# Three attentions of an eight-layer kernel: another order of the V products, of x and Q, of the normalisation and of the drains

**Profiler page.** How to read it: one execution, slowest core, us unless ns; L and a number is a source line. 1 busy time by engine, 2 the same in 40 slices (tenths; PEclk the granted TensorE clock), 3 DMA queues, 4 the chain that set the end, 5 groups by cost and what they waited for, 6 DMA issues and landing times.

```text
span 479.0 us, 8948 instructions
## 1 busy us (share of the span) xinstructions
PE 383.2 (80%) x2970; PEld 243.6 (51%) x2970; DVE 290.8 (61%) x821; ACT 216.0 (45%) x440; POOL 186.5 (39%) x342
## 2 busy tenths in 40 slices
PE   6898868789778867764979967689999878867965
PEld 5455544455445546324978423435545545545343
DVE  3476755265776654579852767755244576675863
ACT  2355544244345541584314764144333345543666
POOL 3455542316555425408020165442336555534000
PEclk9999988789999998976898988568999999998987
DMA  6840000000000000000000000000000000000001
GB/s 177 215 102 3 1 1 1 0 1 1 2 0 3 2 2 1 0 1 0 1 1 1 1 1 1 1 0 1 0 2 1 0 2 3 2 1 0 0 2 44
DMA packets 16792, 6.95 MB, mean 15 GB/s; under 512 B 8025, under 2 KB 16622, under 8 KB 16750
## 3 DMA queue, kind: packets, MB, share of 16 engines
q1 hardware_dynamic: 16750, 6.41, 5.4%
HBM read 5.88 MB, written 0.52 MB: 13 GB/s over the span
## 4 chain that ended last, share of the span: by engine, by line
PE 42%; DVE 15%; issue 10%; ACT 8%; POOL 5%; POOLq 0%; DVEq 0%; ACTq 0%
PE bank_nat L2020 5%; PE bank_nat L2021 5%; PE bank L1880 4%; PE bank_skq L2044 3%; PE bank L2094 3%; PE bank_nat L1861 3%; PE bank L2044 3%; PE bank_nat L1835 2%; POOL h_rstd L621 1%; PE bank_skq L2033 1%; ACT arena L740 1%; DVE xn L1090 1%; DVE arena L1252 1%; PE bank L1823 1%; PE bank L1904 1%
## 5 line engine op out<-in xcount | busy, mean ns | idle before, releaser
L1519 DVE TENSOR_REDUCE q_tok_max<-bank_nat 128x8 f32<-128x1024 f32 x48 | 56.4, 1217 | 9.4 <-PE bank_nat L1835 9.3
L580 POOL TENSOR_TENSOR arena<-arena 128x512 f32<-128x512 f32 x24 | 32.2, 1345 | 52.8 <-DVE arena L1662 31.2
L1662 DVE TENSOR_TENSOR arena<-arena,bank_nat 128x512 f32<-128x512 f32 x24 | 16.5, 687 | 47.5 <-ACT arena L828 42.8
L828 ACT ACTIVATE arena<-bank_nat 128x512 f32<-128x512 f32 x28 | 16.7, 595 | 49.0 <-PE bank_nat L2021 49.0
L2020 PE MATMUL bank_nat<-xn_group_feat,w_gate 128*128 128x512 f32 x56 | 36.3, 736 | 0.0
L1835 PE MATMUL bank_nat<-arena,q_feat 32*128 32x512 f32 x192 | 28.3, 658 | 8.3 <-ACT arena L740 4.6
L1880 PE MATMUL bank<-arena,v_placed 128*32 128x128 f32 x768 | 28.0, 290 | 7.4 <-ACT o_feat L752 6.4
L2021 PE MATMUL bank_nat<-xn_group_feat,w_up 128*128 128x512 f32 x56 | 32.5, 666 | 0.0
L1554 DVE TENSOR_TENSOR x_res<-x_res,bank 128x128 f32<-128x128 f32 x24 | 6.9, 288 | 38.0 <-PE bank L1904 27.2
L740 ACT ACTIVATE arena<-bank_nat 128x1024 f32<-128x1024 f32 x24 | 24.6, 1024 | 10.9 <-PE bank_skq L1861 9.6
L1861 PE MATMUL bank_nat<-arena 32*128 32x256 f32 x192 | 28.1, 411 | 1.3 <-DVE q_tok_max L1519 1.3
(11 more groups left out here) (349 smaller groups left out, 969.8 us busy)
## 6 DMA issues: line engine op xcount, KB each, us to landing
x_res<-in_x_dram SPq DMA_DIRECT2D x2, 256.0 KB, 3.0
ctx_tok<-in_ctx_dram SPq DMA_DIRECT2D x2, 256.0 KB, 3.4
t_nat<-in_L_ffn_w_dram SPq DMA_DIRECT2D x2, 256.0 KB
w_gate<-in_L_ffn_Wg_dram SPq DMA_DIRECT2D x1, 512.0 KB, 4.2
w_up<-in_L_ffn_Wu_dram SPq DMA_DIRECT2D x1, 512.0 KB, 5.2
w_down<-in_L_ffn_Wd_dram SPq DMA_DIRECT2D x1, 512.0 KB, 4.5
w_gate<-in_L_ffn_w_gate_dram SPq DMA_DIRECT2D x1, 256.0 KB, 3.2
w_up<-in_L_ffn_w_up_dram SPq DMA_DIRECT2D x1, 256.0 KB, 3.5
```

Of the source, the lines that this page charges most:

```text
L580: g.tensor_tensor(H[:, Q % 2, :], HU[:, r % 2, :], WB[:, r % 2, :], ALU.mult).then_inc(S["h_ready"], 1)
L1519: v.tensor_reduce(top, sc, AX.X, ALU.max).then_inc(S["max_ready"], 1)
```

**Starting point.**

| | before |
|---|---|
| time, median of 3 runs | 480.54 us (480.0 to 481.04) |
| profiled execution, its own time | 481.53 us |
| profiled execution, span | 479.0 us |
| mean granted TensorE clock | 0.911 of full speed |
| TensorE busy | 383.2 us (80%) |
| VectorE busy | 290.8 us (61%) |
| ScalarE busy | 216.0 us (45%) |
| GpSimd busy | 186.5 us (39%) |

**Computes.**

```python
# x: (8, 128, 128), ctx: (8, 128, 128); 16 heads of 8; each layer adds to x
def attention(q, ctx, Wq, Wk, Wv, Wo):          # biases in the first, an output bias in the third
    Q = (q @ Wq.T).reshape(B, S, 16, 8).transpose(0, 2, 1, 3)
    K = (ctx @ Wk.T).reshape(B, S, 16, 8).transpose(0, 2, 1, 3)
    V = (ctx @ Wv.T).reshape(B, S, 16, 8).transpose(0, 2, 1, 3)
    p = softmax(Q @ K.transpose(0, 1, 3, 2) / sqrt(8), axis=-1)
    return (p @ V).transpose(0, 2, 1, 3).reshape(B, S, 128) @ Wo.T

x = x + attention(layernorm(x), ctx, ...)       # attention 0
x = x + moe(layernorm(x), ...)                  # 8 experts, 6 used, and a shared one
x = x + attention(layernorm(x), ctx, ...)       # attention 1
x = x + quantised_ffn(layernorm(x), ...)        # scales from the largest value of all tokens
x = x + recurrent(layernorm(x), ctx, ctx, ...)  # gated matrix form, 8 heads
x = x + moe(layernorm(x), ...)                  # 16 experts, 2 used, and a shared one
x = x + attention(layernorm(x), ctx, ...)       # attention 2
x = x + ternary_ffn(layernorm(x), ...)          # integer activations, ternary weights, a convolution
```

**Modification.** TensorE's body: x of T+3 and Q of T+2 now follow the scores, ahead of the turn of the output of T-2. The V products wait for the division of the output before (`o_normed`), and no longer for the copy of its turned form (`ot_evac`); for the last tile they wait for one add less. VectorE's body: from the second tile on x is normalised four tiles ahead and behind the row maxima, and the statistics of T-3 follow these too. Drains: the V products of tile 7 come right behind the turn of tile 6's output; the router and the first gate and up products come behind them, the output product of tile 6 later, and the second gate and up products behind the turn of the raw output. The weight turns of the quantised layer move from the second attention's drain into that layer, in place of 14 products of the identity that filled a wait; those of the ternary layer move ahead of the output product of tile 6. In the third attention the integers of the first half of x are made behind the statistics of tile 6 and no longer in the last body. ScalarE's and VectorE's lists in the drains follow this order.

```diff
--- before.py
+++ after.py
@@ -789,16 +789,16 @@
                         evac(flat(KT[:, 0, 4:8]), bias=bqk[:, 1:2])
                     all_tiles(body)
                     ot(Tile(6))
+                    oraw(Tile(7))
                     if beside:
                         beside.router_exp(0)
                         beside.silu(0)
-                    oraw(Tile(7))
+                        beside.silu(1)
+                    ot(Tile(7))
                     if beside:
-                        beside.silu(1)
                         beside.wt(0)
                     if a == 1:
                         setup_quantised()
-                    ot(Tile(7))
                     if a == 2:
                         setup_ternary()
                         s.activation(warm[:, 3:4], warm[:, 0:1], ACT.Silu)
@@ -1547,7 +1547,7 @@
                 def add(T, off=0):
                     n = NT * a + T.t + off
                     dve.wait_ge(S["y_done"], C + n + 1)
-                    if off:
+                    if T.t + off < NT - 1:
                         dve.wait_ge(S["back_done"], C + n + 2)
                     if a != 1:
                         dve.wait_ge(S["xb_ready"], C + NT * (a // 2) + T.t + off + 1)
@@ -1563,14 +1563,16 @@
                         norm_o(T, -2)
                     if T.last:
                         next_norm()
-                    if T.has(-3):
-                        new_stats(T, -3)
-                    if T.has(3):
+                    if T.t < 2:
                         norm_x(T, 3)
                     if T.has(1):
                         row_max(T, 1)
                     if a > 0 and T.first:
                         stats_group(layer, 1)
+                    if T.has(4) and not T.first:
+                        norm_x(T, 4)
+                    if T.has(-3):
+                        new_stats(T, -3)
                     if T.has(-2):
                         add(T, -2)
 
@@ -1583,18 +1585,20 @@
                     row_max(Tile(0))
                     last_add()
 
-                def run(next_norm, next_layer=None):
+                def run(next_norm, next_layer=None, last_layer=None):
                     all_tiles(lambda T: body(T, next_norm))
                     norm_o(Tile(6))
                     new_stats(Tile(5))
                     if next_layer:
                         next_layer()
-                    add(Tile(6))
-                    new_stats(Tile(6))
                     if beside:
                         beside.router(0)
                         beside.gate_up(0)
+                    add(Tile(6))
                     norm_o(Tile(7))
+                    new_stats(Tile(6))
+                    if last_layer:
+                        last_layer()
                     if beside:
                         beside.gate_up(1)
                     add(Tile(7))
@@ -1702,17 +1706,13 @@
             v.tensor_tensor(bo[:, 0, :], bo[:, 0, :], MY[:, 0:P], ALU.add).then_inc(dve_const, 1)
             begin0(lambda: None)
 
-            def first_ints():
-                ternary_norm(0)
-                ternary_ints(0)
-
             att0(lambda: moe0.norm_group(0))
             moe0.run(first1, begin1)
             att1(lambda: quantised_norm(0, 4), lambda: quantised_norm(4, NT - 2))
             quantised()
             recurrent(lambda: moe1.norm_group(0), lambda: moe1.router(0))
             moe1.run(first2, begin2)
-            att2(first_ints)
+            att2(lambda: ternary_norm(0), None, lambda: ternary_ints(0))
             ternary()
 
 
@@ -1868,12 +1868,11 @@
                     pe.wait_ge(S["exp_done"], C + 2 * n + r + 1)
                     if r == 0:
                         pe.wait_ge(S["v_ready"], C + n + 1)
-                        pe.wait_ge(S["ot_evac"], C + n)
+                        pe.wait_ge(S["o_normed"], C + n)
                         if a == 0 and T.t + off == 0:
                             pe.wait_ge(su_evac, 7)
                         else:
-                            last_out = T.t + off if T.t + off == NT - 1 else max(T.t + off - 1, 0)
-                            pe.wait_ge(x_new, NT * ATT[a] + last_out)
+                            pe.wait_ge(x_new, NT * ATT[a] + max(T.t + off - 1, 0))
                     for i in range(2):
                         for c in range(4):
                             w = 128 * i + 32 * c
@@ -1908,15 +1907,15 @@
                         scores(T, 1)
                     if a == 0 and T.first:
                         setup_v(0, 0)
+                    if T.has(3):
+                        xt(T, 3)
+                    if T.has(2):
+                        q(T, 2)
                     if T.has(-2):
                         ot(T, -2)
-                    if T.has(3):
-                        xt(T, 3)
                     if T.has(-1):
                         pv(T, 0, -1)
                         pv(T, 1, -1)
-                    if T.has(2):
-                        q(T, 2)
                     shifted(T)
                     if T.last and beside:
                         pe.wait_ge(S["qz_ready"], C + 2 * NT * (a + 1))
@@ -1957,25 +1956,21 @@
                     turn(Tile(0))
                     all_tiles(body)
                     ot(Tile(6))
-                    if beside:
-                        pe.wait_ge(S["exp_done"], C + 2 * NT * (a + 1))
-                        beside.router(0)
-                    y(Tile(6))
-                    if beside:
-                        beside.gate_up(0)
                     T = Tile(7)
                     pv(T, 0)
                     pv(T, 1)
                     if beside:
-                        beside.gate_up(1)
-                    if a == 1:
-                        setup_quantised()
+                        beside.router(0)
+                        beside.gate_up(0)
                     if a == 2:
                         setup_ternary()
+                    y(Tile(6))
                     back(T)
                     if beside:
+                        beside.gate_up(1)
+                    ot(T)
+                    if beside:
                         beside.weights_t(0)
-                    ot(T)
                     y(T)
                 return first, run
 
@@ -2114,7 +2109,7 @@
                     mm(MK[:, 0:P], colmax[:, stage:stage + 1].to_broadcast([P, P]), ident[:, :], start=True,
                        stop=True).then_inc(S["q_spread"], 1)
 
-                keep_warm(PT[1], 14)
+                setup_quantised()
                 spread(0)
                 keep_warm(PT[1], 6)
                 for gq in range(2):
```

**After the run.** New time over old: 0.9695, so faster.

| | before | after |
|---|---|---|
| time, median (lowest to highest) | 480.27 us (478.43 to 481.04) | 468.93 us (462.95 to 470.7) |
| profiled execution, span | 479.0 us | 461.2 us |
| TensorE busy | 383.2 us | 376.0 us |
| mean granted TensorE clock | 0.911 | 0.894 |

The kernel became faster: ratio 0.9695, 95% interval 0.9597 to 0.9792, which is 14.6 us of 480.27.

What follows compares the result with a forecast made beforehand. The prediction took TensorE to be close to full inside an attention. Bodies 7, second drain 2.5 and third drain 0.5 us sum to 10 of 480.5, giving 470.5 us, range 467 to 476.

Steps and rivals of the forecast that it cites:

- 7 us on the bodies: Attention bodies: closing TensorE's second rest takes away 8.6 us, counted as 7 since a little returns as waits for ScalarE or VectorE.
- 3 us on the drains: Drains behind the attentions: 2.5 us in the second, 0.5 in the third, 0 in the first.
- second rest: TensorE's idle behind the turn of the output two tiles back: 0.24 us for x, 0.56 for the copy in last tiles.
- nine such waits for x: Bodies: 0.24 us each until VectorE has normalised x, three tiles in each attention.
- the move of x and Q: Bodies: x and Q right behind the scores, x normalised a tile earlier, to remove nine times 0.24 us.
- the sum of the rests: Three attentions: 6.4 us of waits for the copy and nine times 0.24 us for x, together 8.6 us.
- The 2.5 us of the second drain: Second attention's drain: V products no longer behind the sixth output's add, weight turns replace idle-filling products; 2.5 us gained.
- The first drain: First attention's drain: last V products precede the router, one chain's gain is the other's loss; 0 us.
- The third: Third attention's drain: integer steps now precede the last add; no more than 0.5 us gained, a guess.
- The way to the other side: Statistics behind row maxima and the first attention's longer drain queue hold TensorE back, its clock falls: 483 us; slower 0.05.

**Why the prediction was too cautious.**

The prediction put 7 us on the bodies, 3 us on the drains, and 470.5 us on the whole. The kernel became 14.6 us faster by the ratio, 465.6 us, below the range of 467 to 476. By the medians of all runs it gained 11.3 us, and 13.4 when it was measured a second time. The direction was right, the sizes of two terms were not: the bodies brought nearly twice their 7 us, and of the drains' 3 us the medians show about 1. As far as that holds, it is luck that the total came as near as it did, since the two misses go opposite ways.

**The main cause is the bodies.** With the new order of the bodies alone, and the old drains, the kernel took 470.14 us against 482.5 (ratio 0.9737); the whole change came to 469.15 beside it (ratio 0.9697). By the ratios that is 12.7 of 14.6 us. The six bodies from the scores of tile 3 (tiles are counted from 0) to the turn of tile 6's output went from 37.95, 35.46 and 35.54 us in the three attentions to 32.30, 31.65 and 31.66: 13.3 us together. Of these, 8.1 us are idle time that the trace of the kernel before names, 6.4 for the copy and 1.6 for x; 2.3 are the place of Q, as the same bodies show with Q alone put back (33.09, 32.40 and 32.38 us); and 1.6, an estimate from what the last stretch of the first and of the second attention lost (2.46 and 0.87 us), are a fall of the clock that did not come again. The remaining 1.3 us no run measured by itself; what the waits cost beyond their idle time is in it, less some 0.9 of new waits for the row maxima.

**That the V products' wait for the copy, and x's wait for VectorE, cost TensorE its second rest** was right, though the prediction counted nine such waits for x where the trace has six. With the wait for the copy alone taken out the kernel took 473.05 us against 481.78, and the same bodies lost 3.38, 2.14 and 2.25 us, 7.8 together. This is more than the 6.4 us of waits on the page, and the surplus lies in the first attention: before, the V products of its last body (those of tile 6) took 1.60 us at a granted clock near 0.6, and with the wait gone that stretch ran at 1.00. With the new order and the old wait the same fell on the third attention's last body: 1.94 us for its V products, behind a wait of 0.56. Such a fall stands in three of the nine attentions that were profiled with the old wait, and in none of the fifteen without it.

**That the move of x and Q is worth only the rest that it fills, and a rest only the idle time that the trace names,** is the step that failed. The prediction counted 0.24 us in three bodies of each attention for the move, put the place of Q at nothing, and took 1.6 us off the sum of the rests. The body went from 5.99 to 5.28 us, and 0.47 of that is no wait in the trace.

Of it, 0.20 is the place of Q: the two Q products take 0.44 us right behind the turn of x and took 0.64 behind the V products. With Q put back behind the V products, and no wait put back, the body was 5.47 us and Q took 0.64 again. The Trainium skill, page TensorEngine Tiling (Array Packing), section Key Properties, states that a change of the tiling mode drains TensorE; the trace agrees, with 0.33 us from the first Q product's start to the second's behind the V products and 0.22 behind the turn of x. Scores and V products use quarters of the array (32x128 and 128x32 in the trace). Before, a body left the quarters three times (turned output and x, Q, output product), now twice.

The other 0.27 went with the waits. Without a rest the turned output and the turn of x take 0.37 us together, in either order, as the products overlap (the first lasts 0.33 us and the second starts 0.17 behind it); with the rest they took 0.89. In the kernel with only the wait for the copy taken out, two bodies of one attention show the price of the rest for x alone: 5.47 us where x was ready, and 5.92 where TensorE rested 0.24 us for it. So that rest cost 0.45.

**Neither half brings it alone.** The prediction added the waits for the copy and for x as if each were worth its own row. With the new order and the old wait the kernel took 480.76 us against 481.78, within its noise: the copy, which the turn of x had partly covered before, then lay open ahead of the V products, 0.84 us from the turned output to them against 0.21 without the wait. With the wait gone and the old order, a body whose x was late still rested 0.24 us and took 5.92. In the six bodies of the second attention the order alone brought 0.41, the wait alone 2.14, and both 3.81 us. In the first attention the two sum to 5.58 of 5.65, since neither alone had the fall of the clock there; in its four bodies ahead of that the order alone brought 0.66, the wait alone 1.07, and both 3.19.

**The 2.5 us of the second drain** were there and were given back. The last add came 1.8 us sooner by the two traces (5.72 us behind the turn of tile 6's output instead of 7.53). But the weight turns came into the quantised layer in place of 14 filling products. Its first 21 us, measured on two kernels that differ in drains alone, ran at a granted clock of 0.60 instead of 0.92, and the fourth of its five largest values was handed on 50.56 us behind that turn instead of 50.29. The lower clock stands in all four profiles with the new drains (0.60 to 0.70) and in none of the four with the old (0.92 to 1.00). The prediction treated the filling products as free to lose. That the weight turns alone caused the lower clock wasn't tried: the drain ahead of them also grew emptier.

**The first drain** was put at zero. The first trace after seems to say 4.4 us for the stage behind it, but the same kernel profiled again took 3.5 us more there, and the new drains alone took 52.19 us, against 52.93 before. Of four profiles with the new drains two are short (48.37 and 48.50 us), of four with the old none (51.43 to 52.99), so whether the new drains make the short stage possible stays open. **The third** brought 0.8 us up to its last add (6.74 to 5.98), of which nothing is seen at the end (49.23 and 49.47 us). The new drains alone came to 481.35 us against 482.5, and with the new bodies the new drains brought 470.14 to 469.15. That is about 1 us each time by the medians; by the ratios it is 5.5 and 1.9 us, with wide intervals, so the size of what they bring stays open.

**The way to the other side** that the prediction named, statistics behind the row maxima, did not come. Only the body of tile 6, which has no x and no Q, now waits some 0.3 us for the row maxima.

**What to carry to other kernels.**

When products of a small tile shape and of the full shape alternate on TensorE, group those of one shape before you count waits: the price of a switch shows in no idle column, only in the distance from one start to the next. A wait is to be priced in the same way, since it also costs the overlap of the products around it (0.45 us here for 0.24 of idle time). A wait and the order behind it are one term, not two: ask what the next wait is once the first is gone. And where products only fill a wait, look at the clock of the stage behind them before you replace them by fewer: here it was lower, and the stage returned what the drain had gained.

**What the runs showed of the hardware.**

One VectorE instruction, the normalisation of 128x128 values behind the second attention, took 0.87 us in some executions and 4.14 us in others of the same kernel. In the long case it began 0.09 us behind the first of a row of GpSimd memsets and ended at 179.35, 0.08 us behind the memset of 1.40 us. The Trainium skill, page SBUF — State Buffer, section Who interferes with whom, states that GpSimd and VectorE's two-port modes share one pair of ports and that the one which comes first holds it for its instruction. The 0.87 us, to just behind the first memset of 0.74, agree with that; in the long case VectorE did not get in between the eight memsets that followed either. The four normalisations behind the first attention show the same, 1.11 us alone and 2.05 beside a GpSimd product.

Beside the GpSimd product TensorE waited 2.17 us for these four, against 0.19, and its granted clock, between its two levels of 1.2 and 2.4 GHz, came to 0.72 over 12 us from their start, against 0.97. The stage of 48.50 us then took 52.04 in another execution of the same kernel. A difference of 4 us in one pair of traces of this kernel is therefore no evidence for a change unless a second trace repeats it.
